# A decoder layer of three sublayers on eight cores: the first sublayer's engines follow one written-out order of 551 stages

## Chip, cores and metric

One Trainium2 chip, 8 cores, one batch element to each core, no traffic between them. The metric is device microseconds of the slowest core, for one launch.

## What is computed

For each batch element x is 256 rows of 512. Three sublayers follow each other, each added to its input and then layer-normed over the 512 columns. Only the first is touched by the change:

```python
mixed = silu(causal_conv4(x @ W_qkv))          # q, k: 8 heads of 128, v: 16 heads of 128
beta, g = sigmoid(x @ W_b), -exp(A_log) * softplus(x @ W_a + dt_bias)
q, k = l2norm(q) / sqrt(128), l2norm(k)
S = S * exp(g_t); S = S + k_t (x) (v_t - k_t S) * beta_t; o_t = q_t S    # a scan over 256 rows, each head by itself
o = o * rsqrt(mean(o * o) + eps) * norm_weight * silu(x @ W_z)
x = layernorm(x + o @ W_out)
```

The second is a cross attention over a context of 256 rows, the third a feed-forward network with weights reduced to their signs.

## The kernel before

The scan is computed in two chunks of 128 rows. Within a chunk the recurrence is a triangular system. The 16 value heads are four groups of four; the groups depend on one another only through tiles, banks and engines. A group goes through these stages (a stage is a name in the program; each engine has a function of that name where it has work in it):

- projection: `pj` (TensorE, line 585; eight tiles of 128 columns, each in two halves of six matmuls, as every product is made of three fp32r parts), `split` (ScalarE line 863 makes the high part of a weight tile, GpSimd line 1141 the low part; a ring of four tiles), `tap` (ScalarE, line 872), `conv` (VectorE, line 1015, three for each tile), `silu`;
- front: `pre`, `kv`, `squares`, `krs`, `decay`, `ssq`, `knorm` (VectorE, line 1021), `kht`, `kk` (TensorE, line 667), `at`, `mask`, `plus_one`, `kdec`; then `jac`, 15 stages that solve the diagonal 16x16 blocks: TensorE lines 676 and 679, then a cast on VectorE, line 1051, for which the next `jac` waits; then `expand`, `turn` (line 688) and three levels `lev_y`, `lev_t` (lines 702 to 731) that merge the blocks;
- back: `z` (four gate tiles, line 585 too), `solve0` to `solve2`, `state`, `ksqs`, `outs` (lines 737, 777), `osum`, `onorm`, `ot`, `ot_gate` (lines 789, 1105), `proj_out` (line 798), `acc`.

Once in the sublayer: `gate` (five parts; beta and g), `context`, `context_keys` and `first_queries` (work for the second sublayer, done here ahead).

`slot_order` (line 220) writes the order of one slot. Line 403 concatenates six of these, i = -2 to 3: a slot holds the projection of group i + 2, the front of group i + 1 and the back of group i, as far as these exist. So TensorE's projection halves stand between `jac` stages, one after each but 1, 3 and 5. Every engine walks the same program and does the stages in which it has work; it executes its own in order, and waits by semaphores:

```python
for n in range(JAC):
    order.append(("jac", n))
    order.extend(behind.get(n, []))
    ...
    if n not in bare:
        half(2)
    else:
        taps(1)
```

A weight tile n is split right behind the stage that frees its place in the ring (tile n - 4's `tap` or `z`). SyncE's loads are a list of their own (line 462) that waits for the splits and for `proj_out`. At the sublayer's end TensorE transposes the normed rows (line 811).

Of the kernel before, what the change touches and what calls it, by code (L numbers as in the profile page):

```python
# [20 lines left out]
GRP = 4  # L21
# [198 lines left out]
def slot_order(last):  # L220

    order = [("pre",), ("z", 0), ("solve0", 0), ("kv",), ("silu_q",), ("squares",), ("krs",), ("z", 1), ("solve1", 0), ("decay", 0),
             ("solve2", 0), ("decay", 1), ("knorm",), ("ssq",), ("z", 2), ("state", 0), ("kht",), ("state", 1),
             ("z", 3), ("kk",), ("ksqs",), ("at",)]
    conv = [("conv", c, back) for c in range(8) for back in (1, 2, 3)]
    halves = [("pj", c, h) for c in range(8) for h in range(2)]
    out = [("proj_out", c, h) for c in range(2) for h in range(HG)]
    ready, done = 0, 0  # L230

    def taps(most):
        nonlocal done
        for _ in range(min(most, ready - done)):
            order.append(conv[done])
            done += 1
            if done in (6, 12, 18):
                order.append(("silu", done // 6 - 1))

    def half(most):  # L240
        nonlocal ready
        if halves:
            c, h = halves[0][1:]
            if h == 0:
                taps(max(0, 3 * (c - 1) - done))
            order.append(halves.pop(0))
            taps(most)
            if h:
                order.append(("tap", c))
                ready = 3 * (c + 1)  # L250
        else:
            taps(most)

    half(0)
    half(0)
    order.append(("solve0", 1))

    behind = {0: [("onorm", 0)], 1: [("solve1", 1)], 3: [("solve2", 1)], 5: [("outs",)], 6: [("osum",), ("ot", 0)],
              7: [("ot_gate", 0), ("onorm", 1)], 11: [("ot", 1)], 12: [("ot_gate", 1)]}
    pool = {1: ("mask", 1), 3: ("mask", 2), 9: ("mask", 3), 12: ("kdec",), 14: ("plus_one",)}  # L260
    bare = (1, 3, 5)
    for n in range(JAC):
        order.append(("jac", n))
        order.extend(behind.get(n, []))
        if n in pool:
            order.append(pool[n])
        if n not in bare:
            half(2)
        else:
            taps(1)  # L270
    order.append(("expand",))
    half(1)
    order += [("turn",), out.pop(0)]
    taps(2)
    for l in range(3):
        order.append(("lev_y", l))
        order.append(out.pop(0))
        if l == 2:
            order.append(("acc", 0))
        order.append(("lev_t", l))  # L280
        if l < 2:
            order.append(out.pop(0))
            half(1)
    order += out
    order.append(("acc", 1))
    while halves:
        half(3)
    taps(24)
    assert done == 24


    order.insert(order.index(("pj", 0, 0)), ("gate", 0))
    for n, c in enumerate((0, 0, 1, 1)):
        order.insert(max(order.index(("tap", c)), order.index(("gate", n))) + 1, ("gate", n + 1))
    for n, stage in enumerate((0, 1, 4, 7, 10)):
        order.insert(order.index(("jac", stage)) + 1, ("context", n))
    for n, stage in enumerate((("solve1", 0), ("solve0", 1), ("solve2", 1), ("ot", 0))):
        order.insert(order.index(stage), ("context_keys", n))
# [12 lines left out]
def layer1(e, a):  # L311
    nc = e.nc
    ctx = ExitStack()
    with ctx:
# [89 lines left out]
        for i in range(-2, STEPS):  # L404
            for name, *args in slot_order(i == STEPS - 1):
# [4 lines left out]
                if 0 <= group < only:  # L410
                    program.append((name, group, *args))
# [1406 lines left out]
```

## Time and profile before

| | us |
|---|---|
| three runs | 448.23, 448.02, 446.2; median 448.02 |
| the profiled execution, its own time | 445.26 |
| its span, slowest core (core 2) | 443.5; the cores 435.0 to 443.5 |
| busy on core 2: TensorE / VectorE / ScalarE / GpSimd | 382.1 / 244.1 / 240.0 / 258.7 |
| first sublayer on core 2 | 0 to 271.9 (first transpose of line 811) |

The time of an execution lies 1.8 us over the span of its slowest core. Busy time is the union of an engine's instructions. In a timeline row the bracket tells how long the engine sat idle before the instruction and who released it; a row without one followed on at once. PEclk is the granted TensorE clock as a share of 2.4 GHz.

### The profile page before, as it was taken

The numbers are of one execution on the slowest core, as the hardware profiler recorded it, in microseconds if no ns is written. First come the engines' busy times: TensorE is split into PE (matmuls) and PEld (weight loads), VectorE is DVE, ScalarE is ACT, GpSimd is POOL, SyncE is SP. The second block draws the span as 40 slices with busy tenths as digits, with TensorE's granted clock in tenths as the row PEclk, the third lists the DMA queues.
The fourth block names the chain that finished last, engine by engine and source line by source line (L and its number), as shares of the span: only waits on it lengthen the run. The fifth ranks groups of instructions, "written<-read, shape, count | busy, mean of one in ns | idle before, by whom it ended". The sixth has DMA issues, their size and how long they took to land. (4 is left out here: it accounts for less than half of the span.)

```text
span 443.5 us, 7986 instructions; the slowest of 8 cores (435.0 to 443.5 us)
## 1 busy us (share of the span) xinstructions
PE 382.1 (86%) x3027; PEld 309.6 (70%) x3027; DVE 244.1 (55%) x464; ACT 240.0 (54%) x500; POOL 258.7 (58%) x224
## 2 busy tenths in 40 slices
PE   3587887989999899996879978785999999889993
PEld 3586886978669786694546853764888888665782
DVE  1553786287752877536445145652776555635544
ACT  3666355935349344592313441447876865645760
POOL 1556597759947599666370074294695955522432
PEclk9798899999999999997989999996999999999998
DMA  7995042000019000640000720899889758000001
GB/s 181 318 285 186 9 137 96 1 2 1 1 54 302 16 1 1 229 129 0 2 1 1 187 86 13 183 271 266 275 215 243 228 166 194 3 0 2 0 2 47
DMA packets 11702, 48.08 MB, mean 108 GB/s; under 512 B 1296, under 2 KB 1808, under 8 KB 9872
## 3 DMA queue, kind: packets, MB, share of 16 engines
q1 hardware_dynamic: 11664, 47.57, 37.5%
q8 instruction: 25, 0.41, 0.4%
q14 instruction: 13, 0.11, 0.1%
HBM read 47.04 MB, written 0.52 MB: 107 GB/s over the span
## 5 line engine op out<-in xcount | busy, mean ns | idle before, releaser
L585 PE MATMUL bank<-xh,w_high 128*128 128x256 f32 x192 | 62.9, 328 | 5.3 <-POOL w_low L1141 2.4
L1141 POOL TENSOR_TENSOR w_low<-wp,w_high 128x512 fp32r<-128x512 f32 x32 | 40.7, 1279 | 41.2 <-ACT w_high L863 41.2
L585 PE MATMUL bank<-xl,w_high 128*128 128x256 f32 x192 | 55.2, 288 | 0.0
L585 PE MATMUL bank<-xh,w_low 128*128 128x256 f32 x192 | 55.2, 287 | 0.0
L1641 POOL TENSOR_TENSOR rot<-rot 128x1024 f32<-128x1024 f32 (+1 forms) x16 | 29.5, 1849 | 33.6 <-DVE rot L1556 33.6
L585 PEld LDWEIGHTS bank<-xh,w_high 128*128 128x128 f32 x192 | 38.0, 198 | 7.6 <-issue 4.4
L585 PEld LDWEIGHTS bank<-xl,w_high 128*128 128x128 f32 x192 | 38.1, 199 | 1.2 <-issue 1.2
L585 PEld LDWEIGHTS bank<-xh,w_low 128*128 128x128 f32 x192 | 37.7, 196 | 0.0
L798 PE MATMUL bank<-wo,at 128*128 128x512 f32 x64 | 34.0, 635 | 1.0 <-DVE at L1105 1.0
L1177 POOL TENSOR_TENSOR mneg<-m,pack 128x512 f16<-128x512 f32 x24 | 27.3, 1162 | 0.0
L1015 DVE SCALAR_TENSOR_TENSOR yv<-bank,pack,yv 128x255 f32<-128x255 f32 (+2 forms) x48 | 22.8, 479 | 5.2 <-ACT yv L872 4.4
L1051 DVE CAST tc<-bank 128x128 f16<-128x128 f32 x56 | 16.1, 287 | 16.1 <-PE bank L679 15.6
L1198 POOL TENSOR_TENSOR v<-v,tk 128x512 f32<-128x512 f32 x4 | 5.1, 1284 | 33.8 <-DVE r L1092 33.8
L1141 POOL TENSOR_TENSOR w_low<-wz,w_high 128x512 fp32r<-128x512 f32 x16 | 20.5, 1280 | 6.9 <-ACT w_high L863 6.9
L1578 DVE TENSOR_TENSOR ll<-bank,lT 128x512 fp32r<-128x512 f32 x8 | 5.5, 692 | 32.5 <-ACT lT L1517 32.5
L863 ACT ACTIVATE w_high<-wp 128x512 fp32r<-128x512 f32 x32 | 19.8, 624 | 5.9 <-DMA wp<-in_W_qkv 5.9
L1556 DVE TENSOR_TENSOR rot<-bank,sinq 128x512 f32<-128x512 f32 (+1 forms) x32 | 21.9, 685 | 0.5
L1760 POOL TENSOR_TENSOR pl<-pf,ph 128x512 fp32r<-128x512 f32 (+1 forms) x8 | 9.9, 1241 | 20.9 <-ACT ph L1751 20.9
L676 PE MATMUL bank<-pack 128*128 128x128 f16 x60 | 13.8, 230 | 7.8 <-DVE tc L1051 7.3
L679 PE MATMUL bank<-tc,mneg 128*128 128x16 f16 x448 | 19.6, 170 | 0.0
L1362 PE MATMUL bank<-xh,w_high 128*128 128x256 f32 x64 | 18.0, 281 | 1.6 <-PEq L464 1.6
L1554 DVE TENSOR_TENSOR rot<-bank,cosq 128x512 f32<-128x512 f32 x24 | 16.4, 685 | 5.1 <-PE bank L1396 3.8
(261 smaller groups left out, 1169.6 us busy)
## 6 DMA issues: line engine op xcount, KB each, us to landing
wp<-in_W_qkv SPq DMA_DIRECT2D x8, 512.0 KB, 12.0
wp<-in_W_qkv SPq DMA_DIRECT2D x4, 1024.0 KB, 13.2
wz<-in_W_z SPq DMA_DIRECT2D x4, 1024.0 KB, 8.8
wo<-in_W_out SPq DMA_DIRECT2D x4, 1024.0 KB, 7.7
wkq<-in_w_kc_q SPq DMA_DIRECT2D x4, 768.0 KB, 11.0
wkv<-in_WgT SPq DMA_DIRECT2D x6, 512.0 KB, 8.3
wp<-in_WqT SPq DMA_DIRECT2D x6, 512.0 KB, 9.1
wkv<-in_WuT SPq DMA_DIRECT2D x5, 512.0 KB, 12.6
```

The costliest lines, as they stand in the source:

```text
L585: ins = pe.matmul(bank, w[:, k, :], x[:, k, :], start=(k == 0 and part == 0), stop=(k == DC - 1 and part == 2))
L679: ins = pe.matmul(FC[:, u * BLK:(u + 1) * BLK], mneg[0][:, u // HG, u % HG, :], unit16[:, u, :] if n == 0 else tc[:, u, :], start=False, s ...
L798: ins = pe.matmul((Y, Z)[c], onT[q][:, c, h, :], wo[:, h, :], start=(h == 0), stop=(h == HG - 1))
L863: act.activation(wh[n % RING], raw_tile(n), ACT.Copy).then_inc(a_wh, 1)
L1015: dve.scalar_tensor_tensor(y[:, back:T], B[6 + c % 2][:, 0:T - back], cw[:, f, c, 3 - back:4 - back], y[:, back:T], ALU.mult, ALU.add).the ...
L1051: dve.tensor_copy(tc, FC[:, 0:2 * HG * BLK].rearrange("p (h t) -> p h t", t=BLK)).then_inc(d_j, 1)
L1141: pool.tensor_tensor(wl[n % RING], raw_tile(n), wh[n % RING].bitcast(F32), ALU.subtract).then_inc(g_wl, 1)
L1177: pool.tensor_tensor(mneg[l][:, c], m[:, c], every(masks16[:, l, :]), ALU.mult).then_inc(g_mask, 1)
L1362: ins = pe.matmul(bA[:, h * T:(h + 1) * T], w[:, h, k, :], x[:, k, :], start=(k == 0 and s == 0), stop=(k == DC - 1 and s == 2))
L1554: dve.tensor_tensor(rot[:, j], src, over(cosq, whole), ALU.mult).then_inc(d_B, 1)
L1556: dve.tensor_tensor(rot2[partners, (1, 0, 2)[j]], src[rows], over(sinq, rows), ALU.mult).then_inc(d_B, 1)
L1641: pool.tensor_tensor(rot[:, tiles], rot[:, tiles], rot2[:, tiles], ALU.add).then_inc(g_rope, 1)
```

## The change

`slot_order` and the loop over slots go. A string of 551 words, `LAYER_1`, holds the whole order, with the places of the splits (`split.2` to `split.47`) among them; `run` walks it. The functions behind the names, the tiles, the banks, the semaphores, SyncE's list and the order of the 48 weight tiles are as before, and so is all of the second and third sublayer. Both orders hold the same 551 stages.

```diff
--- before.py
+++ after.py
@@ -217,95 +217,62 @@
         dve.tensor_scalar(to, x, self.mv[:, t, 0:1], self.rstd[:, t:t + 1], ALU.subtract, ALU.mult).then_inc(self.done, 1)
 
 
-def slot_order(last):
...
-    for n in range(JAC):
-        order.append(("jac", n))
-        order.extend(behind.get(n, []))
-        if n in pool:
-            order.append(pool[n])
-        if n not in bare:
-            half(2)
-        else:
-            taps(1)
...
+LAYER_1 = """
+gate.0.0 pj.0.0.0 gate.0.1 tap.0.0 pj.0.0.1 gate.0.2 pj.0.1.0 conv.0.0.1 pj.0.1.1 split.2 conv.0.0.2 conv.0.0.3
+conv.0.1.1 gate.0.3 pj.0.2.0 pj.0.2.1 split.3 tap.0.1 gate.0.4 pj.0.3.0 pj.0.3.1 pj.0.4.0 conv.0.1.2 conv.0.1.3
...
+"""
+
+
+def layer_1_order():
+
+    for word in LAYER_1.split():
+        name, *numbers = word.split(".")
+        yield (name, *map(int, numbers))
 
 
 def layer1(e, a):
@@ -399,49 +366,20 @@
 
         FRONT = set("pre silu_q squares krs kv decay knorm ssq kht kk at mask plus_one kdec jac expand turn lev_y lev_t".split())
         PROJ = set("pj tap conv silu".split())
-        ONCE = set("gate context context_rows context_keys first_queries".split())
-        program = []
-        for i in range(-2, STEPS):
-            for name, *args in slot_order(i == STEPS - 1):
-                group = {"gate": i + 2, "context_rows": i - STEPS + 3, "context": i - STEPS + 2, "context_keys": i - STEPS + 1,
-                         "first_queries": i - STEPS + 1}.get(
-                    name, i + 2 if name in PROJ else i + 1 if name in FRONT else i)
-                only = 1 if name in ONCE else GRP
-                if 0 <= group < only:
-                    program.append((name, group, *args))
-
-
-        program.remove(("pre", 0))
-        program.insert(program.index(("tap", 0, 4)) + 1, ("pre", 0))
-
-
-
-        first = {"z": lambda j: ("z", j), "pj": lambda c, half: ("pj", c)}
-        tiles, after_stage = [], {}
+        ONCE = set("split gate context context_rows context_keys first_queries".split())
+        program = list(layer_1_order())
+
+        tiles = []
         for name, g, *args in program:
-            if name in first:
-                kind, n = first[name](*args)
-                if (kind, g, n) not in tiles:
-                    tiles.append((kind, g, n))
+            tile = {"z": ("z", g, *args), "pj": ("pj", g, *args[:1])}.get(name)
+            if tile and tile not in tiles:
+                tiles.append(tile)
         place = {tile: n for n, tile in enumerate(tiles)}
-        after_stage["gate", 0, 0] = [2, 3]
-        done, split = set(), RING
-        for stage in program:
-            name, g, *args = stage
-            if name in ("z", "tap"):
-                done.add(("pj" if name == "tap" else "z", g, *args))
-                while split < len(tiles) and tiles[split - RING] in done:
-                    after_stage.setdefault(stage, []).append(split)
-                    split += 1
-
-        def run(eng, stages, split_tile=None):
-            for stage in program:
-                name, g, *args = stage
+
+        def run(eng, stages):
+            for name, g, *args in program:
                 if name in stages:
-                    stages[name](*((g, g % 2) if name not in ONCE else ()), *args)
-                if split_tile:
-                    for n in after_stage.get(stage, []):
-                        split_tile(n)
+                    stages[name](*((g, g % 2) if name not in ONCE else (g,) if name == "split" else ()), *args)
 
         def raw_tile(n):
             kind, g, c = tiles[n]
@@ -954,7 +892,7 @@
                 run(act, dict(gate=gate_, context=context, context_keys=context_keys, z=zt, tap=tap, silu=silu, silu_q=silu_q,
                               squares=squares, osum=osum, kv=kv, decay=decay, kht=kht, lev_y=lev_y, lev_t=lev_t,
                               solve0=solve0, state=state,
-                              first_queries=first_queries), split_tile)
+                              first_queries=first_queries, split=split_tile))
 
                 for t in range(NT):
                     for half in range(2):
@@ -1219,7 +1157,7 @@
                     split_tile(n)
                 run(pool, dict(first_queries=first_queries, krs=krs, context_rows=context_rows, pre=pre, squares=squares,
                                decay=decay, mask=mask, plus_one=plus_one, kdec=kdec_,
-                               ksqs=ksqs, onorm=onorm), split_tile)
+                               ksqs=ksqs, onorm=onorm, split=split_tile))
                 for t in range(NT):
                     norm.root(pool, t)
 
```

How the string moves instructions is shown at three places. First, ScalarE at the start: `gate` parts 1 and 4 among the first splits and taps. Before:

```order
L830 ACTIVATE pack<-pack 128x16
L863 ACTIVATE w_high<-wp 128x512 x2
L872 ACTIVATE yk<-bank,pack 128x256
L863 ACTIVATE w_high<-wp 128x512
L833 ACTIVATE g<-g 128x32
L835 ACT_TABLE_LOAD
L835 ACTIVATE g<-g 128x32
L872 ACTIVATE yk<-bank,pack 128x256
L863 ACTIVATE w_high<-wp 128x512
L839 ACT_TABLE_LOAD
```

and changed (line 833 is now 771, 835 is 773, 839 is 777, 863 is 801, 872 is 810, 877 is 815):

```order
L768 ACTIVATE pack<-pack 128x16
L771 ACTIVATE g<-g 128x32
L773 ACT_TABLE_LOAD
L773 ACTIVATE g<-g 128x32
L810 ACTIVATE yk<-bank,pack 128x256
L801 ACTIVATE w_high<-wp 128x512 x2
L810 ACTIVATE yk<-bank,pack 128x256
L777 ACT_TABLE_LOAD
L777 ACTIVATE eG<-bank 128x32
L777 ACTIVATE kdec<-bank 128x32
```

The exponential and logarithm of `gate.1` come ahead of the first tap and of the splits of tiles 2 and 3.

Second, TensorE from group 0's `decay` to the first stages behind `kk.0`. Before:

```order
L634 MATMUL bank<-pack 128x512
L637 MATMUL bank<-bg,pack 128x128 x4
L647 MATMUL bank<-ones,qsq 128x1 x4
L656 MATMUL bank<-pack,kraw 128x128 x4
L667 MATMUL bank<-khT 128x128 x4
L667 MATMUL bank<-yq,khT 128x128 x4
L585 MATMUL bank<-xh,w_high 128x256
```

and changed, from `ssq.0` on (L585 here is line 647 of before, L572/L575 are 634/637, L594 is 656, L605 is 667, L523 is the projection, line 585 before):

```order
L585 MATMUL bank<-ones,qsq 128x1 x4
L572 MATMUL bank<-pack 128x512
L575 MATMUL bank<-bg,pack 128x128 x4
L594 MATMUL bank<-pack,kraw 128x128 x4
L523 MATMUL bank<-xh,w_high 128x256
L523 MATMUL bank<-xl,w_high 128x256
L523 MATMUL bank<-xh,w_low 128x256
...
L605 MATMUL bank<-khT 128x128 x4
L605 MATMUL bank<-yq,khT 128x128 x4
L523 MATMUL bank<-xh,w_high 128x256
```

Before, nothing stands between `decay`, `ssq`, `kht` and `kk`. Changed, half a projection tile stands between `kht.0` and `kk.0`, and ahead of `ssq.0` are three more halves, two in front of `decay.0.0` and one behind it; `ssq.0` has moved between the two `decay` stages.

Third, TensorE at the last group's first `jac` stages, from `ksqs.2` on before:

```order
L777 MATMUL bank<-st,khT 128x256 x2
L777 MATMUL bank<-st,yq 128x256 x2
L737 MATMUL bank<-r,tt 128x128 x4
L676 MATMUL bank<-pack 128x128
L679 MATMUL bank<-pack,mneg 128x16 x8
L550 MATMUL bank<-pack,ctx_rows 128x128 x2
L676 MATMUL bank<-pack 128x128
L679 MATMUL bank<-tc,mneg 128x16 x8
L559 MATMUL bank<-wkv,kvrT 128x512 x2
```

and changed, from `state.2.0` on (L737 is now L675, L777 is L715, L676/L679 are L614/L617):

```order
L675 MATMUL bank<-w,kd 128x128 x4
L614 MATMUL bank<-pack 128x128
L617 MATMUL bank<-pack,mneg 128x16 x8
L675 MATMUL bank<-w,at 128x128 x4
L715 MATMUL bank<-st,khT 128x256 x2
L715 MATMUL bank<-st,yq 128x256 x2
L614 MATMUL bank<-pack 128x128
L617 MATMUL bank<-tc,mneg 128x16 x8
L523 MATMUL bank<-xh,w_high 128x256
```

The first `jac` of group 3 (the one that reads `pack`) has moved ahead of `state.2.1` and `ksqs.2`, and a gate tile `z.2.3` stands behind the second.

Counted over the whole order, the `jac` stages that follow the one before them with no other TensorE stage between are 3, 0, 0 and 5 in the four groups before, and 8, 0, 0 and 0 now. Sixteen `tap` stages are written ahead of the end of their own projection tile, none before.

## Rows read from the trace of the kernel before

**Rows 1.** Busy time by stretch, core 2: stretch, us, five engines, PEclk, DMA share, GB/s.
```profile
0.00:271.90 271.90, 231.95 (x2063) 191.53 (x2064) 146.91 (x291) 136.95 (x318) 170.19 (x168) 0.96 0.30 91
77.00:131.70 54.70, 51.27 (x507) 43.42 (x505) 34.69 (x69) 29.98 (x74) 40.64 (x39) 1.00 0.02 5
```

**Rows 2.** Timeline of VectorE and ScalarE, 12 to 18 us: the gate chain.
```profile
12.53 0.18 DVE L978 TENSOR_SCALAR g<-g 128x32 f32<-128x32 f32 x1
...
15.66 0.21 ACT L833 ACTIVATE g<-g 128x32 f32<-128x32 f32 x1
...
17.52 0.69 DVE L978 SCALAR_TENSOR_TENSOR g<-g 128x32 f32<-128x32 f32 x1 [4.42 <-ACT g L835]
```

**Rows 3.** Timeline of TensorE, 19 to 42 us: start, length, idle before it, releaser.
```profile
19.74 0.64 PE L537 MATMUL bank<-gate,pack 128*128 128x32 f32 x2 [4.22 <-DVE gate L978]
...
38.26 1.05 PE L647 MATMUL bank<-ones,qsq 128*128 128x1 f32 x8 [0.64 <-POOL qsq L1154]
...
40.64 0.63 PE L656 MATMUL bank<-pack,kraw 128*128 128x128 f32 x4 [1.33 <-DVE ssq L1026]
...
41.96 2.08 PE L667 MATMUL bank<-khT 128*128 128x128 f32 x8 [0.69 <-ACT khT L899]
```

**Rows 4.** Stretch of 24 projection matmuls (line 585), core 2.
```profile
26.40:29.70 3.30, 3.13 (x24) 2.92 (x24) 1.00 0.98 341
```

**Rows 5.** Stretches at the lower clock, core 2, columns as in the first group.
```profile
41.20:48.00 6.80, 6.11 (x29) 6.05 (x28) 3.69 (x6) 0.60 (x1) 1.12 (x2) 0.51 0.01 4
205.20:212.00 6.80, 5.88 (x27) 3.75 (x28) 1.16 (x4) 1.53 (x4) 6.55 (x9) 0.50 0.00 0
```

**Rows 6.** The same stretch on core 5.
```profile
205.20:212.00 6.80, 4.84 (x55) 3.34 (x54) 3.29 (x9) 1.79 (x4) 6.55 (x9) 1.00 0.00 0
```

**Rows 7.** Lines 667 and 811 on core 2: minimum, median, maximum ns, first and last start.
```profile
L667 PE MATMUL bank<-khT x32: 270/275/582, 42.0 to 199.0; 128*128 128x128 f32 x32
...
L811 PE MATMUL bank<-pack,xacc x8: 272/273/329, 271.9 to 275.8; 128*128 128x128 f32 x8
```

**Rows 8.** Lines 667 and 811 on core 5.
```profile
L667 PE MATMUL bank<-khT x32: 270/275/422, 43.4 to 199.3; 128*128 128x128 f32 x32
...
L811 PE MATMUL bank<-pack,xacc x8: 272/273/328, 267.9 to 271.8; 128*128 128x128 f32 x8
```

**Rows 9.** Timeline, group 0's Jacobi stages: TensorE, then VectorE.
```profile
53.87 0.23 PE L676 MATMUL bank<-pack 128*128 128x128 f16 x1 [0.42 <-DVE tc L1051]
...
54.33 0.29 DVE L1051 CAST tc<-bank 128x128 f16<-128x128 f32 x1 [0.51 <-PE bank L679]
```

**Rows 10.** Timeline of TensorE, group 0's levels: first and last wait of five.
```profile
65.20 0.61 PE L688 MATMUL bank<-pack,tf 128*128 128x128 f16 x8 [0.34 <-DVE tf L1058]
...
74.71 0.40 PE L731 MATMUL bank<-tt,yl 128*128 128x128 f16 x4 [0.56 <-DVE yl L1069]
```

**Rows 11.** Timeline of TensorE, 77 to 131.7 us: first and last wait of six.
```profile
95.01 0.38 PE L737 MATMUL bank<-r,tt 128*128 128x128 f16 x4 [0.87 <-DVE r L1092]
...
113.31 0.39 PE L585 MATMUL bank<-xh,w_high 128*128 128x256 f32 x1 [0.36 <-DVE yv L1015]
```

**Rows 12.** Timeline of TensorE, last group's Jacobi stages: first and last wait of nine.
```profile
204.22 0.38 PE L737 MATMUL bank<-r,tt 128*128 128x128 f16 x4 [2.33 <-DVE r L1092]
...
228.30 0.61 PE L688 MATMUL bank<-pack,tf 128*128 128x128 f16 x8 [1.47 <-DVE tf L1058]
```

**Rows 13.** Timeline of TensorE, tail of the layer: first and last wait of four.
```profile
248.69 0.40 PE L737 MATMUL bank<-c,tt 128*128 128x128 f16 x4 [0.78 <-DVE c L1082]
...
264.17 2.81 PE L798 MATMUL bank<-wo,at 128*128 128x512 f32 x6 [1.00 <-DVE at L1105]
```

**Rows 14.** Chain of waits by engine and line: us in total, times, longest.
```profile
POOL w_low L1141 <- ACT w_high L863: 48.1, 22, 9.3
```

**Rows 15.** Timeline of VectorE, one operation in group 0 and in group 1.
```profile
39.73 0.69 DVE L1021 TENSOR_TENSOR kraw<-kraw,rk 128x512 f32<-128x512 f32 x1 [3.87 <-POOL rk L79]
...
83.63 1.69 DVE L1021 TENSOR_TENSOR kraw<-kraw,rk 128x512 f32<-128x512 f32 x1 [0.69 <-POOL rk L79]
```

More of the change, by code:

```diff
@@ L217, in apply @@
         dve.tensor_scalar(to, x, self.mv[:, t, 0:1], self.rstd[:, t:t + 1], ALU.subtract, ALU.mult).then_inc(self.done, 1)
-def slot_order(last):
[L224 to L250, printed above, removed]
-        else:
[L252 to L261, printed above, removed]
-    for n in range(JAC):
-        order.append(("jac", n))
-        order.extend(behind.get(n, []))
-        if n in pool:
-            order.append(pool[n])
-        if n not in bare:
-            half(2)
-        else:
-            taps(1)
[L271 to L298, printed above, removed]
-    order.append(("context_rows",))
-    order.insert(order.index(("solve1", 1)) + 1, ("first_queries", 0))
-    order.insert(order.index(("onorm", 1)) + 1, ("first_queries", 1))
-    if last:
-        for stage in (("ot", 1), ("ot_gate", 1)):
-            order.remove(stage)
-            order.insert(order.index(("proj_out", 0, HG - 1)), stage)
-    return order
@@ new lines @@
+pj.1.5.0 conv.1.4.2 jac.0.11 conv.1.4.3 tap.1.4 pj.1.5.1 jac.0.12 pre.1 conv.1.5.1 silu.1.1 tap.1.5 tap.1.6 jac.0.13
+conv.1.5.2 jac.0.14 expand.0 conv.1.5.3 silu.1.2 pj.1.6.0 mask.0.3 split.16 pj.1.6.1 split.17 turn.0 plus_one.0
+conv.1.6.1 pj.1.7.0 lev_y.0.0 conv.1.6.2 pj.1.7.1 tap.1.7 lev_t.0.0 split.18 split.19 conv.1.6.3 conv.1.7.1
+lev_y.0.1 conv.1.7.2 z.0.0 lev_t.0.1 conv.1.7.3 lev_y.0.2 split.20 silu_q.1 lev_t.0.2 z.0.1 solve0.0.0 kv.1
+squares.1 krs.1 solve1.0.0 decay.1.0 kdec.1 solve2.0.0 ssq.1 decay.1.1 split.21 knorm.1 state.0.0 kht.1 z.0.2
@@ new lines @@
+solve0.1.0 kv.2 proj_out.0.1.3 solve1.1.0 squares.2 krs.2 decay.2.0 ssq.2 decay.2.1 knorm.2 solve2.1.0 kht.2
+split.33 z.1.2 state.1.0 kk.2 state.1.1 ksqs.1 jac.2.0 onorm.1.0 split.34 split.35 z.1.3 pj.3.0.0 solve0.1.1 jac.2.1
+conv.3.0.1 pj.3.0.1 tap.3.0 conv.3.0.2 tap.3.1 split.36 jac.2.2 solve1.1.1 tap.3.2 pj.3.1.0 conv.3.0.3 pj.3.1.1
+jac.2.3 kdec.2 osum.1 solve2.1.1 conv.3.1.1 ot.1.0 pre.3 jac.2.4 conv.3.1.2 ot_gate.1.0 pj.3.2.0 conv.3.1.3 outs.1
+jac.2.5 tap.3.3 pj.3.2.1 pj.3.3.0 conv.3.2.1 onorm.1.1 jac.2.6 conv.3.2.2 conv.3.2.3 silu.3.0 split.37
@@ new lines @@
+conv.3.6.3 lev_y.2.2 tap.3.7 split.43 context_rows.0 proj_out.1.1.2 lev_t.2.2 acc.1.0 conv.3.7.1 proj_out.1.1.3
+solve0.2.0 conv.3.7.2 acc.1.1 conv.3.7.3 kv.3 silu_q.3 squares.3 solve1.2.0 krs.3 z.2.0 decay.3.0 solve2.2.0 ssq.3
+decay.3.1 kht.3 kdec.3 knorm.3 split.44 z.2.1 kk.3 z.2.2 state.2.0 jac.3.0 state.2.1 ksqs.2 jac.3.1 z.2.3 onorm.2.0
+solve0.2.1 jac.3.2 split.45 context.0.0 jac.3.3 solve1.2.1 onorm.2.1 jac.3.4 context.0.1 jac.3.5 ot.2.0 mask.3.1
+jac.3.6 mask.3.2 ot_gate.2.0 solve2.2.1 jac.3.7 at.3 mask.3.3 split.46 context.0.2 jac.3.8 plus_one.3 outs.2 osum.2
@@ L311, in layer1 @@
+ot_gate.3.1 proj_out.3.0.0 acc.3.0 proj_out.3.0.1 proj_out.3.0.2 ot.3.1 acc.3.1 proj_out.3.0.3 proj_out.3.1.0
+proj_out.3.1.1 first_queries.0.1 proj_out.3.1.2 proj_out.3.1.3
+"""
[3 more added lines that the diff above has]
+        yield (name, *map(int, numbers))
 def layer1(e, a):
```

28 lines of the change are left out of this document (added).

## Prediction

> **What bounds the kernel now.** I read the busy time by stretch first. Up to 271.9 us, the end of the first sublayer, TensorE is busy 231.95 us and idle 40; between 77 and 131.7 us it is busy 51.27 of 54.7, and no other engine passes 41 [rows 1]. So TensorE's work sets the pace in the middle, and its idle time can only be won at the start, in group 0's front, and at the end. The order changes neither work nor its durations: the gain is idle time that closes, and time at the lower clock that goes.
>
> The timeline of TensorE tells where the 40 us lie. 7.5 us are the first loads and splits, which do not move. 4.22 us are a wait for the gate chain, and three waits around `kk.0` follow, 0.64, 1.33 and 0.69 us [rows 3]. Group 0's Jacobi stages wait some 0.4 us where nothing stands between them [rows 9]; its levels have five waits, together 3.14 us [rows 10]. A slot in the middle has six, together 2.88 us [rows 11]. The last group's Jacobi stages have nine, together 7.43 us [rows 12], the tail four, together 3.48 us [rows 13]. What ends nearly all of them is a VectorE instruction that a TensorE stage just before has released: a latency with too little TensorE work beside it. The stages that stand in each gap decide, and these are what the change rewrites.
>
> The clock: on core 2 it is granted at about half, 1.2 GHz, from 41.2 to 48 us and from 205.2 to 212 us [rows 5], each time behind a gap of TensorE.
>
> **The change, part by part.**
>
> *Removed or added work:* none. Both orders hold the same 551 stages, and SyncE's list stays. What its loads wait for (splits, `proj_out`) keeps its sequence; I cost it at nothing, since the loads of a group are asked for a slot ahead. If that cover went, ScalarE would wait for a landing at a split.
>
> *Gate chain.* VectorE has the input of `gate.1`'s exponential ready at 12.53 + 0.18 = 12.7 us, but ScalarE runs it at 15.66, behind two splits that wait for a load, a tap and a split; VectorE then sits idle 4.42 us until 17.52 [rows 2]. Now it stands ahead of them: about 3 us earlier, and with it the gate, `conv.0.0` and `pj.0.2`. The splits behind it come later by about 1.5 us; they have slack, as the projection waits for the conv. **-3.0** (0 if the splits end last instead; -4.2, the whole wait [rows 3]).
>
> *Around kk.0.* Four halves of group 1's projection stand in the gaps now. 24 matmuls take 3.13 us [rows 4], so they cover 0.64 + 1.33 + 0.69 = 2.66 us [rows 3]: **-2.7** (0 if the conv of tiles 6 and 7 comes late; -2.7). VectorE's `knorm` takes 0.69 us in group 0 and 1.69 in group 1, where GpSimd works beside it [rows 15]; I take no cost, since GpSimd's next work behind `krs.0` still waits for ScalarE's exponential. The Trainium skill (GPSIMD Engine Reference, Specifications) has GpSimd's SBUF interfaces shared with VectorE and in contention with its two-input instructions; by that rule a denser front could make this one as long as group 1's, 1.0 us more, and the time 433.3 instead of 432.3.
>
> *Clock behind it.* With the gap closed the stretch from 41.2 us should be shorter or gone. 6.8 us of it can cost 3.4 at most, when all of it is bound by TensorE; I take **-2.4** (0 to -3.4).
>
> *Group 0's Jacobi stages.* Their halves have been spent: eight stages follow the one before bare, three did. A bare stage repeats after 0.51 + 0.29 = 0.80 us, of which TensorE waits 0.42 [rows 9]. Five more: **+2.1** (0 to +4.0, if each loses its whole period).
>
> *Group 0's levels* get two more pieces (one half of `pj.1.7` and the gate tile `z.0.0`; one half stood there): half of 3.14 us, **-1.5** (0 to -3.1).
>
> *Two middle slots.* Nothing bare stood here before, and the pieces are spread over the same waits. `solve0` of the second chunk has moved behind a second `jac`, so its operand is ready; `z` tiles stand behind the first. About half of 2 x 2.88: **-3.0** (0 to -5.8).
>
> *Last group's Jacobi stages.* Five were bare. Now each has a `proj_out`, a context or a solve stage behind it, and `state`, `ksqs` and a gate tile are spread over the first three. One gap of 0.4 to 0.6 us I still see, at `solve2.2.1`; the 2.33 and 1.47 us [rows 12] shrink to what one `proj_out` leaves. **-5.0** (-2.5 to -7.4).
>
> *Clock in the last group.* Core 5 runs the same stretch at full clock [rows 6]. From the last `kk` to the first transpose core 2 takes 271.9 - 199.0 = 72.9 us [rows 7], core 5 267.9 - 199.3 = 68.6 [rows 8]: the lower clock costs 4.3 us there. With the gaps closed, **-3.0** (0 to -4.3). The Trainium skill (TensorE: Matmul & The Clock Gate, What's actually happening) says that the lower rate is the default and that activity lifts it. The trace only half agrees: cores 2 and 5 run one program with one set of gaps, and one drops and the other does not. By the rule alone both clock terms would be whole, 3.4 + 4.3, and the time 430.0, which lies in the forecast's own case.
>
> *Tail.* `context_keys` stages stand in two of its four gaps: **-1.5** (0 to -3.5).
>
> *New waits.* Sixteen taps are written ahead of their own tile. There ScalarE stands still, and the splits, copies and `silu` behind it with it; GpSimd's low parts and so TensorE's next tile hang on the splits. These tiles are split some 20 to 50 stages ahead, which hides most. I charge each with the smallest of the middle slot's waits, 0.27 us: **+4.3** (0 to +8.3, with 0.52 each; both are waits of the six [rows 11]).
>
> Sum: -3.0 - 2.7 - 2.4 + 2.1 - 1.5 - 3.0 - 5.0 - 3.0 - 1.5 + 4.3 = **-15.7 us**. The second and third sublayer are as before and only start earlier. Against the profiled execution: span 443.5 to 427.8, its time 445.3 to 429.6. The median of the three runs is 448.0, 2.7 us over the profiled one, and I take the gain from it: **432.3 us**. All favourable ends would give 413.6 (-34.4), all unfavourable ones 457.8 (+9.8).
>
> **Rivals.**
>
> *A: the clock dips only move.* Which core drops is not set by the order alone [rows 5, 6]. The bare Jacobi stages of group 0 leave TensorE idle about four tenths of the time, as the last group's did just ahead of its dip. Then 2.4 + 3.0 us are not won and a new stretch costs another 2.4: 432.3 + 7.8 = 440.1. For it: the metric is the slowest of eight cores, and one that drops is enough. Against: the long single gaps, 4.2, 2.3 and 1.5 us, all become shorter. Chance 0.20.
>
> *B: nothing is won.* TensorE is busy 94% in a middle slot [rows 1]; what fills a hole early is missing later, and the tail keeps its length. Then only the gate chain is left, and the new waits take it back: 448 + 4.3 - 3.0 = 449, with 446 to 450 around it. Against: the last group has 7.4 us of idle time and work that stood elsewhere, TensorE-bound, is moved into it. Chance 0.06.
>
> *C: slower, by ScalarE's queue.* `tap.1.3` stands ahead of `jac.0.0`, its tile ends behind `jac.0.4`; two splits and a `silu` wait behind it, and on GpSimd `mask`, `pre` and `plus_one` behind their low parts. The same is so of the taps 3.1 to 3.6. GpSimd waits already 22 times for ScalarE's splits, 48.1 us in all, 2.2 us each [rows 14]. If a hold of that length reaches TensorE, each costs 2.2: ten of the sixteen make 22 us against 20.0 us of gains without the new waits, 450; all sixteen 35, 463. It decides where a hold costs 1.25 us on TensorE (20.0 / 16). For 12 of them: 454.4. Against: the 22 waits of GpSimd now reach TensorE nowhere in the middle. Chance 0.07.
>
> **Numbers.** The forecast's own case (424 to 438) has 0.67, A 0.20, B 0.06, C 0.07. A measurement of this kernel tells about 0.5% from no change, 2.2 us. Faster by more: 0.67 + A's 0.20 = 0.87. Within: B, 0.06. Slower: C, 0.07. Range 422 to 443: it takes in the forecast's case but for its ends and nearly all of A, and leaves out B and C and 0.05 of the rest.
>
> **What would show each step.** Right: line 833's exponential at about 12.8 us; the first `kk` about 3 us earlier with no wait over 0.3 us ahead of it; `turn` of group 0 some 6 us earlier; middle slots of about 53 us; no wait over 0.8 us among the last group's Jacobi stages; granted clock 1.00 from 200 us on; the first transpose at about 256. The Jacobi stages of group 0 would show eight waits of 0.4. Wrong: a wait of the projection for GpSimd's low parts in any group, ScalarE idle at a tap for more than 2 us with splits behind it, or a lower clock at 55 to 65 us.

## The result, and the profile after

The changed kernel takes 417.17 us (median of 5 runs) where the kernel before takes 448.01: a ratio of 0.931, 95% interval 0.927 to 0.935, 30.8 us less. The forecast was 15.7 us less, and 417.2 lies below the range of 422 to 443. One of the five runs, 431.19, was disturbed, as some runs of the kernel before are; ratios here leave such runs out.

In the profiled execution the slowest core (core 2) has a span of 415.2 us. Busy time by stretch on core 2: the first sublayer, a middle slot (`kk.1` to `kk.2`), and group 0 from its `kk` to its `turn`; columns as in [rows 1].

```profile
0.00:243.60 243.60, 226.63 (x2062) 190.81 (x2063) 140.24 (x291) 136.88 (x318) 169.47 (x168) 0.96 0.35 102
81.30:131.60 50.30, 49.95 (x505) 43.16 (x504) 33.50 (x69) 30.11 (x73) 41.43 (x40) 1.00 0.11 27
37.10:61.10 24.00, 20.64 (x212) 19.02 (x212) 15.00 (x37) 7.39 (x13) 16.78 (x15) 0.64 0.40 108
```

The sublayer ends at 243.6 and not 271.9 [rows 7], 28.3 us earlier; the rest takes 171.6 us in both, so all of the gain of this pair of executions is there. TensorE's idle time fell from 40 us to 17, by 23.0; its busy time fell from 231.95 to 226.63, by 5.3, and that is the clock, since the matmuls are the same. A middle slot takes 50.3 us, and 0.35 of it are idle; 3.4 of 54.7 were [rows 1].

ScalarE and VectorE at the gate chain [rows 2]:

```profile
12.72 0.23 ACT L771 ACTIVATE g<-g 128x32 f32<-128x32 f32 x1 [1.39 <-DVE g L916]
...
14.61 0.19 DVE L916 SCALAR_TENSOR_TENSOR g<-g 128x32 f32<-128x32 f32 x1 [1.31 <-ACT g L773]
14.83 0.18 DVE L916 TENSOR_SCALAR g<-g 128x32 f32<-128x32 f32 x1
15.05 0.19 DVE L916 TENSOR_TENSOR gate<-g,pack 128x32 f32<-128x32 f32 x1
```

Of the waits of TensorE in [rows 3] and [rows 9 to 13] these are left, or stand in their place, in order of time:

```profile
20.10 0.36 PE L523 MATMUL bank<-xh,w_high 128*128 128x256 f32 x1 [1.53 <-issue]
...
26.18 0.39 PE L523 MATMUL bank<-xh,w_high 128*128 128x256 f32 x1 [0.63 <-DVE yv L953]
40.87 0.23 PE L614 MATMUL bank<-pack 128*128 128x128 f16 x1 [0.27 <-DVE mneg L971]
41.67 0.23 PE L614 MATMUL bank<-pack 128*128 128x128 f16 x1 [0.39 <-DVE tc L989]
...
70.63 0.40 PE L669 MATMUL bank<-tt,yl 128*128 128x128 f16 x4 [0.56 <-DVE yl L1007]
202.71 0.66 PE L727 MATMUL bank<-pack,o 128*128 128x128 f32 x4 [0.28 <-POOL o L1148]
235.12 2.81 PE L736 MATMUL bank<-wo,at 128*128 128x512 f32 x6 [0.23 <-DVE at L1043]
238.58 0.66 PE L727 MATMUL bank<-pack,o 128*128 128x128 f32 x4 [0.64 <-POOL o L1148]
```

Between 70.63 and 202.71 stands no wait of 0.2 us. The kind that repeats is that of 0.39 us in group 0's bare Jacobi stages, eight of them. And there the clock falls. Core 2 has it at 0.50, the lower of its two levels (1.2 GHz), for 17.1 us, core 5 at 1.00 but for a few us (PEclk is the last but two):

```profile
44.00:61.10 17.10, 15.17 (x146) 14.06 (x145) 9.71 (x26) 5.41 (x9) 12.64 (x12) 0.50 0.34 93
```

```profile
37.20:57.10 19.90, 16.54 (x213) 15.05 (x213) 14.82 (x37) 7.28 (x13) 15.51 (x14) 0.91 0.45 113
```

The same 551 stages, the same gaps, and from the first `kk` to the first `turn` core 2 takes 24.0 us and core 5 19.9; core 0, at full clock throughout, 18.5. The waits of ScalarE for TensorE at its taps, which I had feared, are there (the chain of waits; total, times, longest), but between 70.63 and 202.71 us none of them comes through to TensorE:

```profile
POOL w_low L1079 <- ACT w_high L801: 39.1, 10, 12.1
ACT yv L810 <- PE bank L523: 27.9, 11, 4.5
```

### The profile page after: what moved, and what is told of

Its sections match the earlier page's. It is cut to its first block and busy times, and to the rows that moved or that the text cites. A ratio compares the mean times of both kernels' runs of the same rounds, so it can differ in the third digit from the quotient of the medians.

```text
span 415.2 us, 7986 instructions; the slowest of 8 cores (405.5 to 415.2 us)
## 1 busy us (share of the span) xinstructions
PE 377.0 (91%) x3027; PEld 309.0 (74%) x3027; DVE 237.4 (57%) x464; ACT 239.8 (58%) x500; POOL 257.8 (62%) x224
## 5 line engine op out<-in xcount | busy, mean ns | idle before, releaser
L523 PE MATMUL bank<-xh,w_high 128*128 128x256 f32 x192 | 63.0, 328 | 4.3 <-POOL w_low L1079 1.7
L523 PE MATMUL bank<-xl,w_high 128*128 128x256 f32 x192 | 56.8, 296 | 0.0
L523 PE MATMUL bank<-xh,w_low 128*128 128x256 f32 x192 | 56.7, 295 | 0.0
L1579 POOL TENSOR_TENSOR rot<-rot 128x1024 f32<-128x1024 f32 (+1 forms) x16 | 29.4, 1845 | 34.3 <-DVE rot L1494 34.3
L523 PEld LDWEIGHTS bank<-xh,w_high 128*128 128x128 f32 x192 | 38.9, 203 | 5.8 <-issue 4.0
L523 PEld LDWEIGHTS bank<-xl,w_high 128*128 128x128 f32 x192 | 39.4, 205 | 0.5 <-issue 0.5
L523 PEld LDWEIGHTS bank<-xh,w_low 128*128 128x128 f32 x192 | 39.3, 205 | 0.0
L810 ACT ACTIVATE yv<-bank,pack 128x256 f32<-128x256 f32 x16 | 7.5, 470 | 27.9 <-PE bank L523 27.9
L1494 DVE TENSOR_TENSOR rot<-bank,sinq 128x512 f32<-128x512 f32 (+1 forms) x32 | 21.9, 685 | 0.5
L617 PEld LDWEIGHTS bank<-tc,mneg 128*128 128x128 f16 x448 | 18.2, 100 | 3.8 <-issue 3.6
L617 PE MATMUL bank<-tc,mneg 128*128 128x16 f16 x448 | 20.2, 172 | 0.0
```

The costliest lines, as they stand in the source:

```text
L523: ins = pe.matmul(bank, w[:, k, :], x[:, k, :], start=(k == 0 and part == 0), stop=(k == DC - 1 and part == 2))
L617: ins = pe.matmul(FC[:, u * BLK:(u + 1) * BLK], mneg[0][:, u // HG, u % HG, :], unit16[:, u, :] if n == 0 else tc[:, u, :], start=False, s ...
L1494: dve.tensor_tensor(rot2[partners, (1, 0, 2)[j]], src[rows], over(sinq, rows), ALU.mult).then_inc(d_B, 1)
L1579: pool.tensor_tensor(rot[:, tiles], rot[:, tiles], rot2[:, tiles], ALU.add).then_inc(g_rope, 1)
```

## The experiments

Sixteen runs follow. The stages are read from the first and last starts of the lines of `kk`, `turn` and the transposes, for all eight cores. "A" is first `kk` to first `turn` (group 0's Jacobi stages), "B" first `turn` to last `kk`, "C" last `kk` to first transpose; us, lowest to highest core. A `kk` is taken at its start, the last one at the start of its last matmul (199.9 on core 2 before); 62.4 stands for 62.3 to 62.5.

| kernel | ratio to before (95%) | first `kk` | A | B | C |
|---|---|---|---|---|---|
| before | 1 | 42.0-44.2 | 22.0-23.2 | 134.6-134.8 | 67.6-72.0 |
| changed, e5 | 0.933 (0.929-0.936) | 36.5-37.9 | 18.5-23.9 | 119.9-120.1 | 62.4 |
| e1 front | 0.983 (0.981-0.984) | 37.1-38.4 | 18.5-23.9 | 134.0-135.0 | 70.5-72.2 |
| e2 middle | 0.993 (0.991-0.994) | 42.9-44.4 | 22.0-23.3 | 131.7-133.6 | 68.5-71.5 |
| e3 back | 0.969 (0.968-0.971) | 43.1-44.9 | 22.0-24.8 | 130.0-132.3 | 62.4 |
| e4 taps late | 0.939 (0.937-0.941) | 37.0-39.5 | 23.2-26.2 | 120.8-121.9 | 62.4 |
| e6 gate alone | 0.993 (0.990-0.996) | 39.6-41.3 | 22.0-23.2 | 134.6-136.0 | 67.7-72.0 |
| e7 gate undone | 0.938 (0.935-0.941) | 40.2-41.2 | 18.4-23.8 | 119.8-120.1 | 62.4 |
| e8 filled | 0.922 (0.920-0.925) | 36.6-37.4 | 18.5-19.8 | 119.9-120.1 | 62.4 |
| e9 tap.1.2 late | 0.938 (0.936-0.941) | 36.9-38.2 | 21.8-26.2 | 119.9-120.2 | 62.4 |
| e10 and low part held | 0.931 (0.928-0.935) | 36.7-38.9 | 19.7-24.0 | 119.8-121.4 | 62.4 |
| e11 others late | 0.930 (0.927-0.932) | 36.7-38.0 | 18.5-20.7 | 120.9-121.1 | 62.4 |
| e12 old, filled | 0.997 (0.994-0.999) | 42.8-44.9 | 21.9-24.7 | 134.6-135.7 | 67.6-71.1 |
| e13 front, middle | - | 36.3-37.8 | 18.5-23.1 | 129.0-131.7 | 70.0-71.5 |
| e14 middle, back | - | 42.7-45.2 | 22.2-22.4 | 121.4-121.6 | 62.4 |
| e15, e16 filled twice | e16 0.926 (0.923-0.928) | 36.5-38.0 | 18.5-18.6 | 119.9-120.1 | 62.4 |

### Thirds of the order

In e1, e2 and e3 one third of the stages stands in the changed sequence and the rest in the old one: up to `z.0.0`, from there to `z.2.0`, and from there on. e4 is the changed order with its sixteen early taps each behind its own tile:

```diff
-... tap.1.2 kdec.0 ... split.11 kk.0 pj.1.2.0 split.12 pj.1.2.1 ...
+... kdec.0 ... split.11 kk.0 pj.1.2.0 split.12 pj.1.2.1 tap.1.2 ...
```

> The stages that the old order places ahead of z.0.0 (the gate chain, group 0's projection and front, group 1's projection) stand in the new relative order, all others as before. Theory 1 (each region gives what its own closed gaps are worth): idle time closes by 6.8 us up to the first kk and by about 2 us in group 0's levels, the Jacobi stages lose 1.6: -7 to -9 us, 439 to 441 us. Rival (the regions only pay together, because the gain comes from pieces carried across their borders): -4 us or less, 444 or more.

> The new relative order only for what the old order places from z.0.0 to z.2.0 (the two middle slots), the rest as before. Theory 1: the twelve waits of 2 x 2.88 us close almost wholly: -5 to -6 us, 442 to 443 us. The prediction had half of it, -3.0: 445. Rival (pieces across borders): within 1.5 us of the kernel before.

> The new relative order only for what the old order places from z.2.0 on (last group's front, its Jacobi stages, the tail). Theory 1: 7.1 us of idle time at the last Jacobi stages, 2.5 in the tail and 4.3 of lower clock: -12 to -14 us, 434 to 436 us, and no lower clock between 200 and 235 us. The prediction's terms for it are -9.5: 438.5. Rival (no work left there to fill with, as it has not been carried over from the slots ahead): -6 or less, 442 or more.

Measured: -7.8, -3.4 and -13.9 us, together 25 of the 31. e1 and e3 came out as theory 1 has them; e2 is short of its -5 to -6. The rest was to be settled by putting two thirds together (e13: front and middle, e14: middle and back).

> The changed order for all stages that stood ahead of z.2.0 (the last group's back) in the order before, the old order behind. The three thirds alone gained 7.8, 3.4 and 13.9 us, 25 together, where the whole gains 31. If the missing 6 us come from stages carried across the border between front and middle: 17 us faster than before (ratio 0.962). If the thirds only add up here: 11 us (0.975).

> The old order for all stages ahead of z.0.0, the changed order behind. If the missing 6 us come from the border between middle and last group: 23 us faster than before (0.948), the stretch from the first turn to the last kk below 127 us. If the thirds only add up here: 17 us (0.961), that stretch 129 us.

No interval came out for these two; by lowest times against the lowest of before, e13 is 13.6 us faster (434.54 against 448.13) and e14 22.0 (426.16). By their expectations e13 lies between the sum of the thirds (11) and a gain from the border (17), and e14 close to its 23 for a border. The trace of e2, core 2, shows what is behind most of it, a wait at the cut: TensorE, then ScalarE, then SyncE's request for the load that ScalarE waits for:

```profile
185.59 1.65 PE L674 MATMUL bank<-w,mi 128*128 128x128 f32 x6 [4.25 <-ACT w L851]
```

```profile
175.35 0.63 ACT L800 ACTIVATE w_high<-wz 128x512 fp32r<-128x512 f32 x1
...
184.42 0.63 ACT L800 ACTIVATE w_high<-wz 128x512 fp32r<-128x512 f32 x1 [5.64 <-DMA wz<-in_W_z]
184.96 0.58 ACT L851 ACTIVATE w<-bank 128x512 f32<-128x512 f32 x1
```

```profile
177.76 0.33 SPq L413 DMA_DIRECT2D wz<-in_W_z  x1
```

ScalarE stands at the split of a gate tile whose weights have not landed, and its copy for `solve1.2.0` stands behind it. SyncE asks for these weights 2.4 us behind the start of the split that frees their place, and they land 6.7 us later. In e2 the next split is reached 3.4 us behind the one that frees the place (184.42 - 5.64 - 175.35). In e14 it starts 9.8 us behind, with the load asked for at the same time as in e2 (177.58):

```profile
175.17 0.63 ACT L800 ACTIVATE w_high<-wz 128x512 fp32r<-128x512 f32 x1
184.95 0.64 ACT L800 ACTIVATE w_high<-wz 128x512 fp32r<-128x512 f32 x1
```

Before the change it is 9.0 us, with it 9.8. So the load is no later in e2; the cut brings its split forward. It is the cover that I named when I costed SyncE's list at nothing, and it is thin: from the request to the split 7.0 us before and 7.4 in the changed kernel, for a load of 6.7. Of the five kernels cut at the thirds only e2 and e13 have this wait (3.8 to 4.9 us on the cores of e2, 2.6 to 4.5 on those of e13); the changed kernel has not either.

The wait costs more than its length, as the clock falls with it (e2, core 2, PEclk is the last but two):

```profile
185.00:190.30 5.30, 4.71 (x22) 0.50 0.85 243
```

Up to 2.65 us go there, half of the 5.3, if all of it is bound by TensorE; on all eight cores of e2 the clock is 0.50 for some of this stretch. So the middle third is worth -3.4 - 4.25 = -7.65 us by the wait alone and up to -10.3 with the clock (an estimate from these rows). The parts make -29.4 to -32.0, and the change gives -30.8; e14 should be -21.6 to -24.2, and is -22.0. The back and the middle add up.

e13 does not quite: it has the wait at the cut too and is 2.4 us faster than -7.8 - 3.4. A piece that crosses the border between front and middle is part of that. With both new, the gate tile `z.0.0` stands between group 0's levels, and TensorE of core 2 waits there once, 0.56 us; in e1 it stands behind them, and the waits are 0.68, 0.23 and 0.42. The rest is open: e13 is measured against one time of the kernel before.

### The gate chain

```diff
-split.2 split.3 pj.0.0.0 pj.0.0.1 tap.0.0 split.4 gate.0.1
+gate.0.1 split.2 split.3 pj.0.0.0 pj.0.0.1 tap.0.0 split.4
```

e6 does this alone in the old order. e7 puts `tap.0.0`, `split.2` and `split.3` back ahead of `gate.0.1` in the changed one; `split.4` stays where the change has it.

> The order before with one piece of the change: gate part 1 stands ahead of the splits of tiles 2 and 3. My prediction's term: -3.0 us (ratio 0.993). Theory 2, that the term was too small because the wait of 4.2 us also ended the full clock in the first projection: the lower-clock stretch at 17 to 24 us goes as well, the first kk stands 4 to 5 us earlier, -4.5 us (0.990). Rival, that the splits end last instead and the gate chain is not what the projection waits for: no more than -1 us (0.998). VectorE's small operations of the gate take 0.2 us each here as in the changed kernel if it was GpSimd's work beside them that made them 0.7 and 1.2 us long; they stay as long if not.

> The changed order with that one piece undone: the tap of tile 0 and the splits of tiles 2 and 3 stand ahead of gate part 1 again. If the pieces add up: slower than the changed kernel by what the piece alone gains on the order before (3 to 5 us, ratio to before 0.938 to 0.942), the lower-clock stretch at 17 to 24 us comes back. If the written-out order takes the loss in, as its later stages have slack: under 1.5 us (0.934).

Measured: -3.3 us alone (0.9927), +2.3 us undone (0.9379 against 0.9327 on the same chip). The first `kk` stands about 3 us earlier and later. My term of -3.0 was right. Theory 2's extra is not shown: its 0.990 lies at the edge of e6's interval, but the stretch of lower clock from about 19 us, which it had go, is on all eight cores of e6 (0.50 from 21 to 23 us on core 2). It is on all eight of e7 too and on none of the changed kernel, so it takes the gate's place and the rest of the new order together to close it. The three gate operations behind the exponential take on core 2, in us: 0.69, 0.18, 1.22 before [rows 2, the first of them], 0.19, 0.18, 0.19 in the changed kernel and in e6, and 0.34, 0.18, 0.19 in e7. The gate standing early takes them out of GpSimd's way, but not only that does, as e7 shows.

### The taps

> The changed kernel, with each of the sixteen taps that stand ahead of their own projection tile moved to right behind it; nothing else moves. The prediction's term of new waits says that the early places cost 4.3 us: 413 us. Theory 1 (what waits behind such a tap on ScalarE has slack, the early place costs nothing): within 1 us of the changed kernel, 416 to 418. Rival: the place behind puts other ScalarE work ahead of the tap and is slower, 419 or more.

e4 is slower than the changed kernel by some 3 us: the early taps gain. One wait is new in its trace, TensorE at group 0's first Jacobi stage, 1.89 us for `mneg`. Three kernels ask why: e9 moves one tap, `tap.1.2`, back behind its tile (the diff above, and nothing else); e10 does so too and holds GpSimd:

```diff
                 def split_tile(n):
                     pool.wait_ge(a_wh, n + 1)
+                    if n == 11:
+                        pool.wait_ge(d_mask, 2)
                     pool.tensor_tensor(wl[n % RING], raw_tile(n), wh[n % RING].bitcast(F32), ALU.subtract).then_inc(g_wl, 1)
```

and e11 moves the fifteen others.

> The changed order with one word moved: tap.1.2 stands behind its own tile again, and so behind the splits of tiles 11 and 12; the other fifteen early taps stay. With all sixteen late, TensorE's first Jacobi stage waited 1.89 us for VectorE's mneg in place of 0.32, while mneg took 2.89 us in place of 1.28 with GpSimd's low part of a tile beside it. Theory: this one tap holds that low part back until mneg is through, so moving it alone gives the wait of 1.9 us and the mneg of 2.9 us back; from the first kk to the first turn at least 1.5 us more on every core, ratio to before 0.937 to 0.939 where the changed kernel has 0.932. Rival, that all the early taps gain a little each by freeing their banks early: a sixteenth of it, mneg stays at 1.28 us and the ratio at 0.932.

> As the run before it, with tap.1.2 late, but GpSimd waits with the low part of tile 11 until VectorE has written both halves of mneg in group 0. If GpSimd's work beside mneg is what makes it long: mneg back at 1.28 us, TensorE's wait back at 0.3 us, ratio 0.932. If mneg is late for another cause (ScalarE's order): it stays at 2.9 us and the time at the run before's.

> The changed order with fifteen of the sixteen early taps behind their own tiles; tap.1.2 stays early (directly behind tap.1.1). Theory: the gain of the early taps is that one, so the stretch from the first kk to the first turn is as in the changed kernel and the whole within 1.2 us of it (the stretch from the first turn to the last kk took 1.0 us more with all of them late): ratio 0.932 to 0.935. Rival, many small gains: 0.938. My prediction had each early tap cost 0.27 us; by it this kernel would be 4 us faster than the changed one, 0.923.

e9 and e10 came out as the theory has it, 0.938 and 0.931; e11 took 0.930, a little less than its 0.932 to 0.935. e9, core 2, VectorE, GpSimd and TensorE:

```profile
39.33 2.88 DVE L970 TENSOR_TENSOR mneg<-m,pack 128x512 f16<-128x512 f32 x2
```

```profile
38.70 2.97 POOL L1078 TENSOR_TENSOR w_low<-wp,w_high 128x512 fp32r<-128x512 f32 x2
```

```profile
42.27 0.27 PE L613 MATMUL bank<-pack 128*128 128x128 f16 x1 [1.88 <-DVE mneg L970]
```

and e10, where GpSimd starts when `mneg` is through:

```profile
40.51 1.28 DVE L970 TENSOR_TENSOR mneg<-m,pack 128x512 f16<-128x512 f32 x2
```

```profile
41.94 2.49 POOL L1080 TENSOR_TENSOR w_low<-wp,w_high 128x512 fp32r<-128x512 f32 x2 [2.02 <-DVE mneg L970]
```

```profile
41.85 0.23 PE L613 MATMUL bank<-pack 128*128 128x128 f16 x1 [0.28 <-DVE mneg L970]
```

Only GpSimd's start differs, and `mneg`, two operations that each read two operands from SBUF, takes 1.28 us and not 2.88. In the changed kernel no wait is written for this: ScalarE stands 2.97 us at `tap.1.2`, so the split of tile 11 comes late, GpSimd's low part with it, and VectorE has the memory for itself. The hold that I had priced at +0.27 us is what makes the fast `mneg`. This agrees with the Trainium skill (SBUF — State Buffer, SBUF: two separate sides), by which VectorE and GpSimd share a pair of ports, and whichever starts first, an operation of VectorE with two SBUF inputs or one of GpSimd, has it for the whole instruction while the other waits. The trace shows them taking turns: the two `mneg` operations of e9 end at 40.54 and 42.21 us, each 0.54 us behind the end of one of GpSimd's two (40.00 and 41.67).

e11 has the fifteen other taps late, and its B is 1.0 us longer than the changed kernel's: together the fifteen gain 1.0 us there. Its ratio is no worse, as its A happened to be 18.5 to 20.7 us; the next section is about that.

### The clock in group 0

e8 puts a matmul whose result nobody reads behind each of the eight Jacobi stages of group 0 that another follows bare; e15 and e16 put two behind the first three.

```diff
                     ins.then_inc(p_j, 1)
+                    if f == 0 and n in (0, 1, 2, 5, 6, 9, 12, 13):
+                        keep_warm(e, pe, X[:, 0:e.warm.shape[1]], 1)
```

> The changed kernel itself, so that the other kernels of this call have it beside them on the same chip. Every theory expects a ratio of 0.931 to the kernel before, and the stretch of lower granted clock from about 40 us on again on some cores and not on others.

> The changed kernel with one more TensorE matmul of 512 columns, whose result nobody reads, behind each of the eight Jacobi stages of group 0 that another one follows bare. Theory: these eight waits of 0.4 us let the clock drop on five cores, which costs 4 us from the first kk to the first turn (24.0 against 19.9 us); with the waits filled the granted clock stays at 1.00 there and the time falls by 3 to 4 us (ratio to before 0.923). Rival 1, that the drop has another cause (the chip's, not this core's idle time): the lower clock stays and the matmuls, twice as long at it, are in the way: +1 to +3 us. Rival 2, that the stretch does not end at the slowest core's end because something else sets it: within 1 us of the changed kernel.

> The changed kernel with the eight fills of one matmul, and two behind the Jacobi stages 0 to 2, where three of eight cores still fell to half the clock for 3.4 us and took 19.8 us to the first turn in place of 18.5. Theory: those waits of 0.15 us close, all eight cores stay at 18.5 to 18.7 us, 1 us faster than with one matmul each (ratio 0.920). Rival, that the drop needs no idle time of TensorE: again some cores at 19.8 or more, and 0.2 us more for the second matmuls (0.923).

> The same kernel as the run before it, for its time against the kernel before, which its chip did not give. By the stretch from the first kk to the first turn, 18.5 us on all eight cores there against up to 24.0 in the changed kernel, it should be 4.5 to 5.5 us faster than the changed kernel's 417.5: 412.5 (ratio 0.920). If the slowest core's end is set by the rest of the kernel instead (168.9 to 173.1 us from the first transpose on): 0.923, as with one matmul each.

e8 takes 412.96 us, 4.7 less than the changed kernel by the ratios on the same chip (0.922 and 0.933). Five cores keep the full clock; three lose it for a few us (0.91 over the stretch), and A tells them apart, 18.5 and 19.8. Cores 0 and 3 (PEclk is the last but two):

```profile
37.00:57.00 20.00, 18.45 (x236) 15.21 (x236) 15.35 (x38) 8.66 (x17) 17.00 (x16) 1.00 0.43 125
```

```profile
37.00:57.00 20.00, 18.54 (x223) 15.34 (x222) 14.58 (x37) 7.66 (x14) 15.75 (x15) 0.91 0.39 113
```

With two fills, A is 18.5 or 18.6 us on all sixteen cores of the two traces, where the changed kernel shows 18.5 to 24.0: the lower clock here does need TensorE's idle time, and costs up to 5.5 us. The Trainium skill's rule (TensorE: Matmul & The Clock Gate, What's actually happening), that the lower rate is the default and activity lifts it, agrees with this. The time did not follow. The lowest of e15 is 413.04 us (against 448.13 of the kernel before on its chip), where e8's runs take 412.4 to 413.8. So the second fills win nothing: from the first transpose on the cores of e15 take 168.9 to 173.1 us, and which of them ends last is set there, as the rival of e16 had it. e16 is no better than e8 either: 416.86 us beside a kernel before of 450.58 on its chip, ratio 0.926. From the first transpose on its cores took 170.2 to 174.7 us, e8's 169.1 to 172.0, and part of that is a lower clock of another kind. Cores 0 and 4 (stretch, TensorE's busy time, granted clock, DMA):

```profile
280.00:300.00 20.00, 20.00 (x123) 0.86 0.77 232
```

```profile
280.00:300.00 20.00, 20.00 (x127) 0.95 0.84 261
```

TensorE is busy all of the 20 us, and the clock is 0.86 on all of cores 0 to 3 and 0.95 on all of 4 to 7; e5, e8 and e15 have 1.00 there. No fill reaches this one, as there is no idle time to fill. The denser start is not needed for it: e14, with the old front and on another chip, has 0.81 from 300 to 340 us on all of cores 4 to 7, busy all of that time, and 1.00 on cores 0 to 3. What brings it was not tried.

e12 tests my clock term in the last group on the old order: seven such matmuls ahead of the wait of 2.33 us [rows 12], one behind each of the five bare Jacobi stages.

> The order before, with matmuls whose result nobody reads in the idle time of the last group: seven of 512 columns ahead of the wait of 2.33 us at solve0.2.1, and one behind each of the five bare Jacobi stages. My clock term for the last group: the gaps are what lets the clock drop there, so the granted clock at 205 us stays at 1.00 on every core, the stretch from the last kk to the first transpose takes 67.6 us on each as it did on core 5 and not 72.0, and the time falls by 3.0 to 4.3 us (0.991 to 0.993). Rival, that the drop comes from outside the core: it stays on most cores, and the time is the same or 1 us more.

The time fell by 1.4 us (0.9968, 95% 0.9943 to 0.9992), less than the 3.0 to 4.3 expected and more than the rival's none. Granted clock of its core 2 in the four stretches of the last group:

```profile
206.00:212.00 6.00, 4.34 (x46) 1.00 0.00 0
212.00:227.10 15.10, 12.56 (x140) 1.00 0.01 2
227.10:232.00 4.90, 4.90 (x29) 0.65 0.00 0
```

The drop at 205 us [rows 5] has gone there, and from the last `kk` to the last `turn` six cores take 26.1 to 26.3 us where five had 27.9 or more. It has not gone on cores 1 and 4 (0.86 and 0.72 from 206 to 212 us), where, as on the others, waits of 0.7 to 1.1 us are left in spite of the fills. And behind the wait of 1.47 us at `turn`, which e12 leaves, four cores drop, core 2 among them. So these fills take the drop at 205 us from five cores of eight to two, not to none as expected: the term's mechanism is borne out, not its size. What closing both gaps does is shown by the changed order of this part: C is 62.4 us on all eight cores of all twelve traces that have it.

## Where the prediction held and where it failed

In terms of idle time and clock on core 2: the forecast had idle time fall by 10.3 us and the clock give 5.4; measured were 23.0 and 5.3. That the clock as a whole fits is luck: of its two terms one had the wrong sign on this core, and a stretch that I had left out made up for it. The idle time was forecast at less than half. Of the 12.7 us that were missing, 4.3 are the new waits, 6.8 the shares taken of gaps that closed, 1.6 the gate chain, `kk.0` and group 0's Jacobi stages.

- **New waits, +4.3: the first step that failed, and the largest miss of one term.** Measured 0 or below. I charged each of sixteen taps with the smallest wait that the trace had, though I had written that 20 to 50 stages of distance hide them, and never asked what ScalarE's standing still would keep GpSimd from doing. One of them keeps `mneg` fast (e9, e10: about 3 us of time with the clock behind it), fifteen gain 1.0 us in B (e11).
- **The halves: the second step that failed.** Levels and middle slots at -4.5: the idle time from the first `turn` to the last `kk` fell by 8.2 us (from 9.93 to 1.76), and the middle third alone is worth at least 7.65 us by the runs. "About half" of a gap was a hedge, with no row behind it: where TensorE's work stands ready in a gap, the whole gap closes. The last group's Jacobi stages: -5.0 forecast, -7.1 of idle time measured; the tail -1.5 against -2.5.
- **Gate chain, -3.0:** -3.3 alone, 2.3 when undone. Right. **Around kk.0, -2.7:** with the gate chain 5.7 forecast, 6.8 of idle time on core 2. Right but for 1.1.
- **Group 0's Jacobi stages, +2.1:** eight waits of 0.39 us, as said; +1.6 of idle time.
- **Clock behind kk.0, -2.4:** wrong in sign for core 2, where the stretch at half the clock became 17.1 us long. Rival A had this mechanism, a new stretch behind the bare Jacobi stages; it is what happened on five cores of the profiled run, and with its waits filled the kernel takes 4.7 us less (e8). What I left out stands against it: a stretch of lower clock from about 17 to 25 us, on every core before and on none after. **Clock in the last group, -3.0:** core 1 kept the full clock there before, and its 67.6 us became 62.4; core 2's 72.0 became 62.4. So the gaps gave 5.2 and the clock 4.4 on core 2, where I had 6.5 and 3.0: -9.6 for terms of -9.5, right in sum.
- **SyncE's list, 0:** right, but the cover is 7 us for a load of 6.7, not the slot that I wrote; e2 shows what it is worth, 4.25 us and the clock behind it.
- Of what I had said would show the steps: the exponential at 12.72 us, the eight waits, no wait over 0.8 in the last group and 1.00 from 200 us to the sublayer's end came; the first `kk` came 4.9 us earlier and not 3, `turn` of group 0 4.1 and not 6, middle slots take 50.3 and not 53, the first transpose is at 243.6 and not 256. Two of the signs against are there too: the lower clock at 55 to 65 us, and ScalarE idle for 2.97 us at a tap with splits behind it. The second I had read the wrong way round.
- Rivals B and C had no part: GpSimd waits less for ScalarE's splits, 39.1 us against 48.1 [rows 14].

The best kernel measured is e8, 0.922 of the kernel before, 413.0 us.

## What to carry to other kernels

Price a gap by what stands ready to fill it, and where that is enough TensorE work, price it whole and not by a half. When an engine is made to wait, ask what it releases later and whom that lets run alone: a hold on ScalarE spared VectorE 1.6 us of GpSimd's company. And when an order is cut for an experiment, look at the cut itself first; the 6 us that seemed to need an explanation were mostly a split that the cut had moved ahead of its weights, and the lower clock behind that wait.

## What the runs showed of the hardware

- Two operations on VectorE with both inputs in SBUF took 2.88 us beside a pair of GpSimd's subtractions and 1.28 without; GpSimd's pair 2.97 and 2.49. The two engines took turns, one operation each.
- In the same stretch, with the same eight waits of 0.39 us, core 2 ran 17.1 us at half the clock and core 0 none: 24.0 and 18.5 us. With the waits closed it was 18.5 or 18.6 on sixteen of sixteen cores.
- One wait of 3.8 to 4.9 us (e2) was followed by the lower clock on eight of eight cores, 5.3 us of it at 0.50 on core 2.
- A second kind of lower clock fell on a busy TensorE (20.00 of 20.00 us), in that stretch equal for the four cores of a die: 0.86 and 0.95 in e16, 0.81 and 1.00 in e14.
